# One block for the four stages of a transformer layer kernel, with the last turn of attention beside the first experts

## The chip, the cores and the metric

One Trainium2 chip, all eight of its cores. Two cores share a batch element of 1024 tokens, and each writes the output of 512 of them. The metric is the time in microseconds of the slowest core; lower is better. Engines are called PE (TensorE), DVE (VectorE), ACT (ScalarE), POOL (GpSimd) and SP (SyncE, which here only starts transfers).

## The reference, cut to what matters

```
x = x + attn_a(layernorm(x))     # 16 heads of 8; weights relu(q k / sqrt(8)), divided by their sum; w_out, residual, layernorm
x = x + ffn(layernorm(x))        # router, top 2 of 8 experts, and 2 shared ones: down(silu(proj) * gate)
x = x + attn_b(layernorm(x))     # state space: convolution, delta, a scan over the tokens for 16 states, skip gate
x = x + ffn(layernorm(x))        # the same experts once more

# the division in attn_a
w = relu(scores)
attn = w / (sum(w, axis=-1) + 1e-6)
```

The tokens of a core are 8 tiles of 128. Its other half (tiles 0 to 3, "chunk 0" of the experts) is computed for the keys, values and the state that reach into its own half (tiles 4 to 7, "chunk 1").

## The kernel before, in words

There are four stages. Each opens its own `nc.Block()`, fills in one program per engine, and closes the block; when a block closes, all engines meet at a barrier before any of them goes on.

**Attention** (`attention`, L150) goes through 64 steps: PE computes scores (L455), ACT and DVE apply the relu and write to `w` (L289, L371), PE sums values (L467) into the PSUM bank `psO`. After eight steps a block of four heads is done: ACT copies `psO` to `oT` (L295), PE turns it with four transposes into `psM` (L474, `turn`), and DVE divides by the sums with three instructions (L380, L382, L386, `normalise`) into `heads`. Seven of the eight turns lie among later steps. The eighth has none behind it: L501 and L502 on PE, L401 on DVE. The chain of the first experts for chunk 0 (`turn_heads` to `parts_out`, `FIRST_CHUNK`, L127) has already run among attention's steps.

**First experts** (`Experts.run(True)`, L740) take 2 chunks of 10 experts. For each one PE computes `psP` and `psG` with three products each (`up`, L934, products at L692), ACT applies silu (L849), DVE multiplies (L894, L899, `hide`), ACT and POOL split the result in a high and a low part (L857, L823), and PE adds it up with three products (`down`, L952). PE's queue begins with `up(0, 0)`, `turn_heads(1)` (L699), `up(0, 1)`, `project_heads(1)` (L709), `up(0, 2)` (L989 to L1001). ACT's begins with `gate(0, 0)`, `heads_out(1)` (L584), `gate(0, 1)`. DVE's begins with `hide(0, 0)`, `hide(0, 1)`, then `out_sum` (L603). Further steps of chunk 1 are placed behind experts of chunk 0 by the table `NEXT`. Beside chunk 1 run the first steps of the state space stage for the other half (`StateSpace.at`, L1238).

**State space** (`StateSpace.run`, L1293): DVE starts with `take` (statistics, L1095 to L1103), POOL takes roots (L1109) and a shift (L1406). ACT makes decays (`decay`, L1439), two of them before it normalises its own half (L1115), whose transposes (L1131) and copy (L1136) stand before decay 3. PE's queue begins with two spreads of a row to 128 partitions (L1549), which DVE's feeds (L1359) read. DVE and ACT then go through 16 units of the other half and 16 of the own one.

**Last experts** (`Experts.run(False)`): one chunk. POOL zeroes `parts` (L562) and then takes the root (L85), DVE computes statistics (L73), waits for the root and normalises four tiles (L88), PE runs 18 warming products on `psC` (L976), turns the normalised tiles (L719), runs 7 more, and routes. The store ends the kernel.

SBUF and PSUM tiles of a stage are given back when it ends; the next one's lie in the same places. The PSUM banks are taken in the order in which the tiles are named.

Of the kernel before, what the change touches and what calls it, by code (L numbers as in the profile page):

```python
# [5 lines left out]
F32 = mybir.dt.float32  # L6
F32R = mybir.dt.float32r
BF16 = mybir.dt.bfloat16
ALU = mybir.AluOpType
# [6 lines left out]
P = 128  # L16
TB = S // P
HALF = S // 2
HALVES = S // HALF
CT = HALF // P  # L20
H, HD = 16, 8
HG = 4
GROUPS = H // HG
# [6 lines left out]
MT = ME // P  # L30
# [110 lines left out]
def attention(nc, k, a, ff):  # L141

    with ExitStack() as ctx:
# [14 lines left out]
        w = sb("w", [P, W_RING, 2, HALF])  # L158
        oT = sb("oT", [P, 2, HALF])
        den, inv_den = sb("den", [P, CT, HG]), sb("inv_den", [P, CT, HG])  # L160
        scores = [pb(f"scores{j}", 2 * HALF) for j in range(RING)]
# [8 lines left out]
        o_copied, o_turned, o_steps, o_done = sem("o_copied"), sem("o_turned"), sem("o_steps"), sem("o_done")  # L170
        block = ctx.enter_context(nc.Block())

# [12 lines left out]
        def wait_split(eng, which, g, half):  # L185

            if (which, g, half) in FIRST:
                eng.wait_ge(first_split, FIRST.index((which, g, half)) + 1)
            else:
                spread = [(COMPACT.index((which, half)), g) in spreads for spreads in SPREAD_SETS].index(True)  # L190
                eng.wait_ge(strips_loaded[spread], len(SPREAD_SETS[spread]) * TERMS * 16)

        @block.sync
# [135 lines left out]
        def _(dve):  # L329
# [43 lines left out]

            step = Chain(o_steps)

            def normalise(b):

                t = psM[:, :].rearrange("p (t h c) -> p t h c", t=CT, h=HG)
                dve.wait_ge(o_turned, b + 1)
                step.did(dve.tensor_scalar(den[:, :, :], t[:, :, :, HD], KERN_EPS, None, ALU.add))  # L380
                step.wait(dve)
                step.did(dve.reciprocal(inv_den[:, :, :], den[:, :, :]))  # L382
                step.wait(dve)
                half, g = b // GROUPS, b % GROUPS
                out = k.heads[:, half * CT:(half + 1) * CT, g * HG * HD:(g + 1) * HG * HD].rearrange("p t (h d) -> p t h d", d=HD)
                dve.tensor_tensor(out, t[:, :, :, 0:HD], inv_den[:, :, :].unsqueeze(3).broadcast_to([P, CT, HG, HD]),  # L386
                                  ALU.mult).then_inc(o_done, 1)

            for m in range(STEPS + 1):
                for q in range(4 * m, 4 * m + 4):  # L390
                    if q < 2 * PAIRS and not ON_ACT[q]:
                        relu(q)
                kind, *what = tasks.get(m - 1, ("",))
                if kind == "turn":
                    normalise(*what)
                if kind == "compact":
                    compact_low(COMPACT.index(tuple(what)))
                for stage in ff.dve_stages:
                    if FIRST_CHUNK[stage] == m:
                        ff.dve_stages[stage](dve, 0)  # L400
            normalise(BLOCKS - 1)  # L401

        @block.tensor
        def _(pe):
# [65 lines left out]

            def turn(b):
                pe.wait_ge(o_copied, b + 1)
                for t in range(CT):
                    mm = pe.transpose(psM[:, t * P:(t + 1) * P], oT[:, b % 2, t * P:(t + 1) * P], k.ident[:, :])  # L474
                mm.then_inc(o_turned, 1)

# [5 lines left out]
            for m in range(STEPS):  # L482
                if m + 1 < STEPS:
                    score(m + 1)
                if m in tasks:
                    pe.wait_ge(*free)
                    kind, *which = tasks[m]
                    if kind == "compact":
                        project_heads(*which).then_inc(projected, 1)
                        free = first_split, len(FIRST) + COMPACT.index(tuple(which)) + 1  # L490
                    elif kind == "turn":
                        turn(*which)
                        turned += 1
                        free = o_done, turned
                    else:
                        if which[0] == "turn_heads":
                            pe.wait_ge(o_done, GROUPS)
                        ff.pe_stages[which[0]](pe, 0)
                        free = release[which[0]]
                values(m)  # L500
            pe.wait_ge(*free)  # L501
            turn(BLOCKS - 1)  # L502

# [14 lines left out]
class Experts:  # L518
# [220 lines left out]

    def run(self, first_done, out=None, beside=None):  # L740


        nc, k, chunks, after_attention = self.nc, self.k, self.chunks, self.after_attention
        with ExitStack() as ctx:  # L744
# [12 lines left out]
            o_copied, o_turned, o_added = sem("o_copied"), sem("o_turned"), sem("o_added")  # L757
            self.o_added = o_added
            block = ctx.enter_context(nc.Block())
            w1, w2 = k.w1_parts, k.w2_parts  # L760
# [66 lines left out]
            def _(pool):  # L827
                if not first_done:
                    self.zero_parts(pool)
                    for stage in self.pool_stages:  # L830
                        self.pool_stages[stage](pool, 0)

                def body(c, s):
# [51 lines left out]
            def _(dve):  # L885
# [29 lines left out]
                if first_done:  # L915
                    hide(0, 0)
                else:
                    self.in_stats(dve, 0)
                    self.in_norm(dve, 0)
# [10 lines left out]
            def _(pe):  # L930
# [58 lines left out]
                if first_done:  # L989
                    up(0, 0)  # L990
                    self.turn_heads(pe, 1)
                    up(0, 1)
                    self.project_heads(pe, 1)
# [61 lines left out]
class StateSpace:  # L1055
# [237 lines left out]
    def run(self):  # L1293
# [3 lines left out]
        with ExitStack() as ctx:  # L1297
# [8 lines left out]
            part = sb("part", [P, PARTS_OUT, MT, HALF])  # L1306
            psD, psX = [pb(f"psD{j}") for j in range(BANKS)], [pb(f"psX{j}") for j in range(5)]
            psT, psC, psL, psZ = psX[0], psX[1:3], psX[1], psX[2:4]
# [12 lines left out]
            y_summed, y_ready, out_done, out_added = sem("y_summed"), sem("y_ready"), sem("out_done"), sem("out_added")  # L1321
            block = ctx.enter_context(nc.Block())
            own = HALVES - 1
# [101 lines left out]
            def _(act):  # L1425
# [24 lines left out]

                act.wait_ge(k.neg_a_ready, 1)
                for j in range(len(UNITS) * MT):
                    if j == AT_DECAY["normalise"]:
# [31 lines left out]
            def _(dve):  # L1485
# [13 lines left out]
                def scan(i):  # L1499
                    n = UNITS[i][1]  # L1500
                    for e in range(MT):
# [9 lines left out]
                        if not OUT_ON_POOL[n]:  # L1511
                            dve.wait_ge(walked, j + 1)
                            dve.wait_ge(c_loaded[n % ROWS], (n // ROWS + 1) * 16)
                            dve.tensor_tensor(part_place(n)[:, e], state[:, i % SSM_RING, e], c_all[:, n % ROWS], ALU.mult).then_inc(dve_out, 1)

                self.take(dve, own)
                dve.wait_ge(self.xT_ready, 1)
# [139 lines left out]
def build_program(nc, a, out):  # L1657
    with ExitStack() as ctx:
# [63 lines left out]

        k.consts_total, k.ffn_weights_total, k.ssm_weights_total = 5 * 16, 7 * 16, 14 * 16
        with ExitStack() as ff1_place:
            ff1 = Experts(nc, k, ff1_place, "ffn1", 0, HALVES, True)
            with ExitStack() as early:
                load_weights(early)
                attention(nc, k, a, ff1)
            ssm = StateSpace(nc, k, ff1_place, ff1)
            ff1.run(True, beside=ssm)  # L1730
            ssm.run()
# [56 lines left out]
```

## Time and profile before

| what | us |
|---|---|
| three runs | 337.73, 337.93, 338.08 (median 337.93) |
| the profiled execution, its own time | 338.3 |
| its span on the slowest core (7) | 336.5 |
| spans of the eight cores | 334.0 to 336.5 |
| busy on core 7: PE, DVE, ACT, POOL | 298.0, 236.1, 215.5, 148.0 |

A timeline row says when an instruction started on the slowest core (us from the span's start), how long it took, and in brackets how long its engine had been idle and what ended that. PE matmuls are pipelined: the next one starts before the one in front of it has ended. "PEq" or "POOLq" as the releaser is another engine's sequencer, which at these places is the barrier between two blocks.

### The profile page before, as it was taken

Reading aid. Unit: us, or ns where it says so; the run is one execution under the profiler, and the core shown is the slowest. Engines: PE = TensorE matmul, PEld = TensorE weight load, DVE = VectorE, ACT = ScalarE, POOL = GpSimd, SP = SyncE. Lnnn points to the kernel's source line nnn. Section 1 sums busy time; section 2 is a strip of 40 time slices with the busy share of each in tenths; the row PEclk is TensorE's granted clock in tenths of the full one; section 3 lists DMA queues with packets and bytes.
Section 4 is the critical chain, followed back from the end, with each engine's and each line's share of the span. In section 5 each row is a group of like instructions: output and inputs, shape, how many; then the busy total and the mean of one; then the engine's idle time right before and its main releaser. Section 6 shows DMA issues by size and latency. Waiting matters only on the chain. (4 is left out here: it accounts for less than half of the span.)

```text
span 336.5 us, 5070 instructions; the slowest of 8 cores (334.0 to 336.5 us)
## 1 busy us (share of the span) xinstructions
PE 298.0 (89%) x1565; PEld 147.1 (44%) x1565; DVE 236.1 (70%) x492; ACT 215.5 (64%) x401; POOL 148.0 (44%) x122
## 2 busy tenths in 40 slices
PE   7999999999999997989889976984839999988995
PEld 3532222222324224657656542332335555456673
DVE  4587868768777782797563158967895999766564
ACT  1368677876888794534443282999797999502652
POOL 3100007992140000764384142997667998410661
PEclk9999999999999999999999995798567999999998
DMA  5033329440000000000000040264303353000001
GB/s 141 0 93 105 97 50 283 104 117 2 2 0 2 0 3 1 1 2 0 0 2 0 1 118 15 64 109 110 102 16 79 76 112 94 0 2 0 1 2 31
DMA packets 15772, 16.29 MB, mean 48 GB/s; under 512 B 4225, under 2 KB 9922, under 8 KB 15746
## 3 DMA queue, kind: packets, MB, share of 16 engines
q1 hardware_dynamic: 15026, 15.31, 17.9%
q10 hardware_dynamic: 720, 0.66, 0.8%
q8 instruction: 13, 0.21, 0.3%
q14 instruction: 13, 0.11, 0.1%
HBM read 11.90 MB, written 0.39 MB: 37 GB/s over the span
## 5 line engine op out<-in xcount | busy, mean ns | idle before, releaser
L289 ACT ACTIVATE att_w<-att_scores 128x512 f32<-128x512 f32 x151 | 80.0, 609 | 21.9 <-PE att_scores L455 21.6
L371 DVE TENSOR_SCALAR att_w<-att_scores 128x512 f32<-128x512 f32 x105 | 68.3, 687 | 21.7 <-PE att_scores L455 19.4
L823 POOL TENSOR_TENSOR ffn_hidden_low<-ffn_hidden,ffn_hidden_high 128x512 fp32r<-128x512 f32 (+1 forms) x30 | 37.3, 1251 | 83.9 <-ACT ffn_hidden_high L857 83.9
L467 PE MATMUL att_psO<-att_w,att_v_in 128*32 128x512 f32 x512 | 70.7, 604 | 3.3 <-issue 3.3
L1377 POOL TENSOR_TENSOR ssm_part<-ssm_state,ssm_c_all 128x1024 f32<-128x1024 f32 x15 | 35.4, 2363 | 9.7 <-DVE ssm_state L1510 7.3
L455 PEld LDWEIGHTS att_scores<-att_q,att_k 32*128 32x128 f32 x256 | 13.0, 181 | 53.7 <-issue 52.7
L894 DVE TENSOR_TENSOR ffn_silu<-ffn_silu,ffn_psC 128x512 f32<-128x512 f32 (+1 forms) x26 | 16.7, 644 | 25.3 <-PE ffn_psC L950 23.3
L455 PE MATMUL att_scores<-att_q,att_k 32*128 32x512 f32 x256 | 33.7, 495 | 0.8 <-ACT att_v_in L282 0.4
L849 ACT ACTIVATE ffn_silu<-ffn_psP 128x512 f32<-128x512 f32 (+1 forms) x32 | 18.2, 574 | 23.5 <-PE ffn_psP L692 23.4
L1643 PE MATMUL ssm_psX<-ssm_part,ident 128*128 128x512 f32 x60 | 31.7, 623 | 0.0
L1229 POOL TENSOR_TENSOR ssm_feed<-ssm_dx,ssm_b_all 128x1024 f32<-128x1024 f32 x12 | 28.1, 2365 | 3.9 <-DVE ssm_feed L1496 2.5
L857 ACT CAST ffn_hidden_high<-ffn_hidden 128x512 fp32r<-128x512 f32 (+1 forms) x32 | 18.9, 593 | 11.3 <-DVE ffn_hidden L899 10.3
L1448 ACT ACTIVATE ssm_scaled<-ssm_dx_turned,ssm_b_columns 128x256 f32<-128x256 f32 x56 | 23.8, 495 | 2.0 <-PE ssm_psX L1592 2.0
L1592 PEld LDWEIGHTS ssm_psX<-ident,ssm_scaled 128*128 128x128 f32 x112 | 14.9, 153 | 21.5 <-issue 11.1
L1592 PE MATMUL ssm_psX<-ident,ssm_scaled 128*128 128x128 f32 x112 | 18.7, 296 | 6.1 <-ACT ssm_scaled L1448 6.0
L899 DVE TENSOR_TENSOR ffn_hidden<-ffn_silu,ffn_psG 128x512 f32<-128x512 f32 (+1 forms) x32 | 20.8, 653 | 4.2 <-PE ffn_psG L692 3.4
L1496 DVE SCALAR_TENSOR_TENSOR ssm_feed<-ssm_psD,ssm_feed 128x512 f32<-128x512 f32 x32 | 20.3, 685 | 4.6 <-ACT ssm_psD L1439 4.6
L1439 ACT ACTIVATE ssm_psD<-ssm_suffix,neg_a 128x512 f32<-128x512 f32 x32 | 20.4, 680 | 4.9 <-PEq L744 3.1
L467 PEld LDWEIGHTS att_psO<-att_w,att_v_in 128*32 128x32 f32 x512 | 11.9, 108 | 21.1 <-issue 11.8
L252 POOL TENSOR_TENSOR xn<-xn,b_out 128x1024 f32<-128x1024 f32 x1 | 2.4, 2383 | 41.7 <-DMA part_rows<-in_part_rows 41.7
L1510 DVE TENSOR_TENSOR_SCAN ssm_state<-ssm_suffix,ssm_carry,ssm_psX 128x512 f32<-128x512 f32 x14 | 17.8, 1278 | 3.1 <-PE ssm_psX L1592 2.8
L1510 DVE TENSOR_TENSOR_SCAN ssm_state<-ssm_dx,ssm_carry,ssm_psX 128x512 f32<-128x512 f32 x14 | 17.9, 1279 | 2.3 <-PE ssm_psX L1592 1.8
(248 smaller groups left out, 524.5 us busy)
## 6 DMA issues: line engine op xcount, KB each, us to landing
ssm_c_all<-bc_rows SPq DMA_DIRECT2D x16, 256.0 KB, 4.2
ssm_b_all<-bc_rows SPq DMA_DIRECT2D x12, 256.0 KB, 4.9
att_k<-att_two_terms SPq DMA_DIRECT2D x28, 64.0 KB, 2.1
att_q<-att_two_terms SPq DMA_DIRECT2D x28, 64.0 KB, 2.1
w<-in_fc SPq DMA_DIRECT2D x1, 1024.0 KB, 8.7
x<-in_x SPq DMA_DIRECT2D x2, 256.0 KB, 5.1
w<-in_fc SPq DMA_DIRECT2D x1, 512.0 KB, 6.2
conv_w<-in_conv_w SPq DMA_DIRECT2D x1, 512.0 KB
```

Source lines behind the costliest of these rows:

```text
L289: act.activation(w[:, u % W_RING, j], scores[u % RING][:, halves[j]], ACT.Relu, scale=SCALE).then_inc(act_relu, 1)
L371: dve.tensor_scalar(w[:, u % W_RING, j], scores[u % RING][:, halves[j]], SCALE, 0.0, ALU.mult, ALU.max).then_inc(dve_relu, 1)
L455: pe.matmul(scores[u % RING][:, halves[j]], qk["k"][r, g, kt * P:(kt + 1) * P], qk["q"][r, g, halves[half]], start=True, stop=True).then_i ...
L467: mm = pe.matmul(psO[j * STRIP:(j + 1) * STRIP, :], v_in[:, kt, (g * HG + j) * VW:(g * HG + j) * VW + STRIP], w[:, (2 * m + j // 2) % W_RI ...
L823: eng.tensor_tensor(hidden_low[:, n % RING_H, cols], hidden[:, n % RING_H, cols], hidden_high[:, n % RING_H, cols].bitcast(F32), ALU.subtr ...
L899: dve.tensor_tensor(hidden[:, n % RING_H, cols], silu[:, s % 2, cols], psG[s % 2][:, cols], ALU.mult).then_inc(hidden_ready, 1)
L1229: pool.tensor_tensor(self.feed[:, i % SSM_RING], self.dx[:, :, cols], b, ALU.mult).then_inc(self.pool_feed, 1)
L1377: pool.tensor_tensor(part_place(n), state[:, OWN_AT[n] % SSM_RING], c, ALU.mult).then_inc(pool_out, 1)
L1448: ins = act.mul(scaled[:, place % 2, t], dx_turned[:, t], b_columns[:, t, n:n + 1])
L1510: dve.tensor_tensor_scan(state[:, i % SSM_RING, e], decay_place(i, e)[0], made, carry[:, n, e:e + 1], ALU.mult, ALU.add).then_inc(walked, 1)
L1592: mm = pe.transpose(psF[e][:, t * P:(t + 1) * P], scaled[:, place % 2, t, e * P:(e + 1) * P], k.ident[:, :])
L1643: mm = pe.matmul(psY[e][:, :], k.ident[:, :], part_place(n)[:, e], start=False, stop=(n == MN - 1))
```

## The change

Everything is put in one block, opened once in `build_program`. Each stage adds its engine programs to it, so no barrier stands between stages. What the barriers had held is held by waits on semaphores: the state space stage's ACT waits for the last copy of `psO`, its DVE for the last addition to `x`, the last experts' DVE for the last addition of the state space stage. `oT`, `den` and `inv_den` of attention lie where they outlive it. In the state space stage the five banks `psX` are taken ahead of the three banks `psD`.

The last turn and normalisation leave attention's end. PE's new order is `up(0, 0)`, last turn, `up(0, 1)`, a wait for the normalised heads, `turn_heads(1)`, `project_heads(1)`, `up(0, 2)`. DVE's is `hide(0, 0)`, last normalisation, `hide(0, 1)`. ACT's order is the same. In the last experts POOL zeroes `parts` behind the root, not ahead of it.

```
@@ attention
-        oT = sb("oT", [P, 2, HALF])
-        den, inv_den = sb("den", [P, CT, HG]), sb("inv_den", [P, CT, HG])
+        oT, den, inv_den = k.oT, k.den, k.inv_den
-        block = ctx.enter_context(nc.Block())
+        block = k.block
...
-            normalise(BLOCKS - 1)
...
             pe.wait_ge(*free)
-            turn(BLOCKS - 1)
+        def last_turn(pe):
+            turn(pe, BLOCKS - 1)
+        def last_normalise(dve):
+            normalise(dve, BLOCKS - 1)
+        def last_heads(pe):
+            pe.wait_ge(o_done, BLOCKS)
+        return last_turn, last_normalise, last_heads
@@ Experts.run
-            block = ctx.enter_context(nc.Block())
+            block = k.block
+            last_turn, last_normalise, last_heads = last_block or (None, None, None)
...
                 if not first_done:
-                    self.zero_parts(pool)
                     for stage in self.pool_stages:
                         self.pool_stages[stage](pool, 0)
+                    self.zero_parts(pool)
...
                 if first_done:
                     hide(0, 0)
+                    last_normalise(dve)
                 else:
+                    dve.wait_ge(k.out_added, MT)
                     self.in_stats(dve, 0)
...
                 if first_done:
                     up(0, 0)
+                    last_turn(pe)
+                    up(0, 1)
+                    last_heads(pe)
                     self.turn_heads(pe, 1)
-                    up(0, 1)
                     self.project_heads(pe, 1)
@@ StateSpace.run
-            psD, psX = [pb(f"psD{j}") for j in range(BANKS)], [pb(f"psX{j}") for j in range(5)]
+            psX, psD = [pb(f"psX{j}") for j in range(5)], [pb(f"psD{j}") for j in range(BANKS)]
-            block = ctx.enter_context(nc.Block())
+            k.out_added = out_added
+            block = k.block
...
                 act.wait_ge(k.neg_a_ready, 1)
+                act.wait_ge(self.experts.o_copied, self.experts.chunks + 1)
...
+                dve.wait_ge(self.experts.o_added, self.experts.chunks + 1)
                 self.take(dve, own)
@@ build_program
+        k.block = ctx.enter_context(nc.Block())
         with ExitStack() as ff1_place:
             ff1 = Experts(nc, k, ff1_place, "ffn1", 0, HALVES, True)
+            k.oT, k.den, k.inv_den = (ff1_place.enter_context(nc.sbuf_tensor("att_" + n, s, F32)) for n, s in (
+                ("oT", [P, 2, HALF]), ("den", [P, CT, HG]), ("inv_den", [P, CT, HG])))
             with ExitStack() as early:
                 load_weights(early)
-                attention(nc, k, a, ff1)
+                last_block = attention(nc, k, a, ff1)
             ssm = StateSpace(nc, k, ff1_place, ff1)
-            ff1.run(True, beside=ssm)
+            ff1.run(True, beside=ssm, last_block=last_block)
```

## Rows read from the trace of the kernel before

**Rows 1.** First line of the profile page

```profile
span 336.5 us, 5070 instructions; the slowest of 8 cores (334.0 to 336.5 us)
```

**Rows 2.** Timeline of core 7, attention's end and first experts: start us, us, instruction [idle before]

```profile
128.82 0.59 ACT L295 COPY att_oT<-att_psO 128x512 f32<-128x512 f32 x1 [1.14 <-PE att_psO L467]
...
129.56 0.63 PE L474 MATMUL att_psM<-ident,att_oT 128*128 128x128 f32 x4 [0.77 <-ACT att_oT L295]
130.22 0.17 DVE L380 TENSOR_SCALAR att_den<-att_psM 128x16 f32<-128x16 f32 x1 [2.53 <-PE att_psM L474]
...
130.72 0.29 DVE L386 TENSOR_TENSOR heads<-att_psM,att_inv_den 128x128 f32<-128x128 f32 x1
...
131.48 0.47 PE L692 MATMUL ffn_psP<-ffn_xnT_high,w_high 128*128 128x512 f32 x1 [1.30 <-PEq L143]
...
132.46 0.60 ACT L849 ACTIVATE ffn_silu<-ffn_psP 128x512 f32<-128x512 f32 x1 [3.05 <-PE ffn_psP L692]
...
132.95 0.60 PE L699 MATMUL ffn_psX<-ident,heads 128*128 128x128 f32 x4
...
133.59 0.59 ACT L584 COPY ffn_headsT<-ffn_psX 128x512 f32<-128x512 f32 x1 [0.53 <-PE ffn_psX L699]
...
133.63 0.69 DVE L899 TENSOR_TENSOR ffn_hidden<-ffn_silu,ffn_psG 128x512 f32<-128x512 f32 x1 [2.62 <-PE ffn_psG L692]
...
134.78 1.05 PE L709 MATMUL ffn_psY<-w_out,ffn_headsT 128*128 128x128 f32 x8
135.06 0.69 DVE L899 TENSOR_TENSOR ffn_hidden<-ffn_silu,ffn_psG 128x512 f32<-128x512 f32 x1 [0.73 <-PE ffn_psG L692]
...
135.59 0.48 PE L692 MATMUL ffn_psP<-ffn_xnT_high,w_high 128*128 128x512 f32 x1
...
135.95 0.69 DVE L603 TENSOR_TENSOR ffn_y<-ffn_psY,xn 128x512 f32<-128x512 f32 x1 [0.20 <-PE ffn_psY L709]
```

**Rows 3.** Timeline of core 7, first experts' end and start of the state space stage

```profile
206.44 0.87 DVE L1095 BATCH_NORM_STATS2 ssm_stats<-x 128x6 f32<-128x128 f32 x4 [0.32 <-PEq L744]
...
206.59 5.50 PE L1549 MATMUL ssm_psX<-low,ident 96*128 96x512 f32 x6 [2.30 <-PEq L744]
...
210.10 1.66 ACT L1115 ACTIVATE ssm_xr<-x,ssm_shift,ssm_roots 128x128 f32<-128x128 f32 x4 [2.32 <-POOL ssm_shift L1406]
...
213.58 8.05 ACT L1439 ACTIVATE ssm_psD<-ssm_suffix,neg_a 128x512 f32<-128x512 f32 x13
```

**Rows 4.** Timeline of core 7, state space stage's end and start of the last experts

```profile
298.18 0.52 POOL L562 MEMSET ffn_parts<- 128x512 bf16 x1 [8.04 <-POOLq L1297]
298.21 0.87 DVE L73 BATCH_NORM_STATS2 ffn_in_stats<-x 128x6 f32<-128x128 f32 x4 [0.32 <-PEq L1297]
...
298.37 4.04 PE L976 MATMUL ffn_psC<-spread,ident_b 128*128 128x512 bf16 x18 [1.20 <-PEq L1297]
...
299.79 1.02 POOL L85 TENSOR_TENSOR ffn_in_rstd<-ffn_in_var_eps,minus_half 128x4 f32<-128x4 f32 x1 [1.09 <-DVE ffn_in_var_eps L79]
300.85 1.12 DVE L88 TENSOR_SCALAR ffn_xn<-x,ffn_in_moments,ffn_in_rstd 128x128 f32<-128x128 f32 x4 [1.14 <-POOL ffn_in_rstd L85]
...
302.25 0.60 PE L719 MATMUL ffn_psX<-ident,ffn_xn 128*128 128x128 f32 x4
```

**Rows 5.** Source view of line 88: ns min/median/max, first and last start us

```profile
L88 DVE TENSOR_SCALAR ffn_xn<-x,ffn_in_moments,ffn_in_rstd x12: 334/341/1324, 101.3 to 301.6; 128x128 f32<-128x128 f32 x12
```

**Rows 6.** Timeline of core 7 at two overlapping instructions of the first experts

```profile
145.91 1.29 POOL L823 TENSOR_TENSOR ffn_hidden_low<-ffn_hidden,ffn_hidden_high 128x512 fp32r<-128x512 f32 x1
146.07 1.21 DVE L88 TENSOR_SCALAR ffn_xn<-x,ffn_in_moments,ffn_in_rstd 128x128 f32<-128x128 f32 x1
```

**Rows 7.** Timeline of core 6, attention's end and first experts

```profile
129.73 0.29 DVE L386 TENSOR_TENSOR heads<-att_psM,att_inv_den 128x128 f32<-128x128 f32 x1
...
136.55 0.69 DVE L603 TENSOR_TENSOR ffn_y<-ffn_psY,xn 128x512 f32<-128x512 f32 x1 [0.20 <-PE ffn_psY L709]
```

**Rows 8.** Windows view of core 6: busy us (x) of PE, PEld, DVE, ACT, POOL, clock, DMA

```profile
131.50:134.90 3.40, 3.40 (x12) 2.72 (x11) 0.69 (x1) 1.35 (x3) 0.00 (x0) 0.50 0.01 2
```

More of the change, by code:

```diff
@@ L191, in wait_split, with normalise, turn @@
                 eng.wait_ge(strips_loaded[spread], len(SPREAD_SETS[spread]) * TERMS * 16)
+        step = Chain(o_steps)
+        def normalise(dve, b):
+            t = psM[:, :].rearrange("p (t h c) -> p t h c", t=CT, h=HG)
+            dve.wait_ge(o_turned, b + 1)
+            step.did(dve.tensor_scalar(den[:, :, :], t[:, :, :, HD], KERN_EPS, None, ALU.add))
+            step.wait(dve)
+            step.did(dve.reciprocal(inv_den[:, :, :], den[:, :, :]))
+            step.wait(dve)
+            half, g = b // GROUPS, b % GROUPS
+            out = k.heads[:, half * CT:(half + 1) * CT, g * HG * HD:(g + 1) * HG * HD].rearrange("p t (h d) -> p t h d", d=HD)
+            dve.tensor_tensor(out, t[:, :, :, 0:HD], inv_den[:, :, :].unsqueeze(3).broadcast_to([P, CT, HG, HD]),
+                              ALU.mult).then_inc(o_done, 1)
+        def turn(pe, b):
+            pe.wait_ge(o_copied, b + 1)
+            for t in range(CT):
+                mm = pe.transpose(psM[:, t * P:(t + 1) * P], oT[:, b % 2, t * P:(t + 1) * P], k.ident[:, :])
+            mm.then_inc(o_turned, 1)
         @block.sync
@@ L372, in relu @@
                                   ALU.mult, ALU.max).then_inc(dve_relu, 1)
[L374 to L387, printed above, removed]
             for m in range(STEPS + 1):
@@ L394, in _ @@
                 if kind == "turn":
-                    normalise(*what)
+                    normalise(dve, *what)
                 if kind == "compact":
@@ L469, in values @@
                 mm.then_inc(valued, 1)
[L471 to L475, printed above, removed]
             release = {"turn_heads": (ff.headsT_ready, 1), "project_heads": (ff.y_taken, 1), "turn_xn": (ff.xn_low_ready, 1),
@@ L491, in _ @@
                     elif kind == "turn":
-                        turn(*which)
+                        turn(pe, *which)
                         turned += 1
@@ L738, in turn_parts, with run @@
         mm.then_inc(self.parts_turned, 1)
-    def run(self, first_done, out=None, beside=None):
+    def run(self, first_done, out=None, beside=None, last_block=None):
         nc, k, chunks, after_attention = self.nc, self.k, self.chunks, self.after_attention
@@ L757, in run @@
             o_copied, o_turned, o_added = sem("o_copied"), sem("o_turned"), sem("o_added")
-            self.o_added = o_added
-            block = ctx.enter_context(nc.Block())
+            self.o_added, self.o_copied = o_added, o_copied
+            block = k.block
+            last_turn, last_normalise, last_heads = last_block or (None, None, None)
             w1, w2 = k.w1_parts, k.w2_parts
```

## The prediction, made before the change was run

> **What bounds the kernel now.** I read the profile's page first: the slowest core spans 336.5 us [rows 1]. Its chain of waits reaches back only to the warming products of the last experts, started at 298.37 [rows 4], so no one engine sets the whole; the change has to be followed where the stages meet. There the timeline shows what each engine waited for.
>
> At attention's end the chain is serial: ACT's copy ends at 129.41, PE's turn starts at 129.56, DVE's division runs from 130.22 to 131.01, and PE's first expert product starts at 131.48 after 1.30 us of idling for the barrier [rows 2]. ACT's copy starts when the last value product ends, so the products of attention are over at 128.8: PE could start on the experts 2.7 us earlier.
>
> At the second meeting DVE stands still for 0.32 us between its last addition and its statistics, PE for 2.30 us, but PE's spreads are not what comes late: ACT waits 2.32 us for POOL's shift, which follows from DVE's statistics, and after its own normalisation runs 13 decays back to back (0.62 us each) [rows 3]. So DVE's statistics, POOL, ACT set this meeting, and then ACT alone for a while.
>
> At the third DVE again stands still for 0.32 us, and the chain is statistics, POOL's root (to 300.81), DVE's normalisation (300.85 to 301.97), PE's turn at 302.25. That turn is 0.28 us late because the 18 warming products, started at 298.37, are still running [rows 4].
>
> **Barriers two and three, removed.** A DVE instruction that waits for its own engine starts about 0.05 us after the end of the one before: the divisions' three start 0.50 us from first to last and take 0.17 and about 0.25 us of it [rows 2]. So 0.32 becomes 0.05, a gain of 0.27 us on DVE at each.
>
> Second meeting: POOL, ACT and the decays follow DVE, so they gain the 0.27. PE's first spreads start some 2 us sooner, so DVE's feeds no longer wait for them; but decays 2 and 3 stand in ACT's queue behind the normalisation and gain no more than it does, and ACT is continuous from then on. PE's spreads leave the way for the transposes a little sooner. I take **0.3 us**; ends: 0 if ACT's 2.32 us wait goes to something new, 0.8 if DVE's lead (about 1.2 us at the second feed) is kept by POOL's feeds.
>
> Third meeting: with 0.27 on DVE and PE's warming products begun about 1 us sooner, the turn would come 0.5 us sooner. But POOL's zeroing of `parts` (0.52 us) moves from beside DVE's statistics, where it cost nothing, to directly behind the root, where DVE's normalisation starts 0.04 us later [rows 4]. How that pair gets on is shown by the same line elsewhere: a tile takes 341 ns in the median and 1324 at most [rows 5], and 1210 ns where POOL's L823 had started 0.16 us before it; both then end within 0.08 us of each other [rows 6]. So DVE's instruction sits until POOL's ends. If the zeroing blocks as L823 does, it costs 0.5 us. I take 0.45, as that pair is the nearest, and the net is **0.05 us**; ends: 0 and 0.5. The zeroing is needed only much later, by the shares, and costs nothing there.
>
> The Trainium skill says (SBUF — State Buffer, section "Who interferes with whom") that a DVE instruction in a two-port mode and a GpSimd instruction exclude each other for a whole instruction, whichever was issued first going first, and that `tensor_scalar` can enter such a mode. By that rule the third meeting nets 0 if the zeroing is issued first and 0.5 if the normalisation is. The trace agrees as far as it goes, with 1210 ns beside 341, but there POOL's instruction also reads.
>
> **Attention's end.** Worked out from 128.8, with distances of [rows 2]. From PE's first product to `turn_heads` is 1.47 us (131.48 to 132.95). From `turn_heads` to `project_heads` is 1.83, of which 1.47 are again an `up`, so four transposes hold the queue for 0.36. `up(0, 0)` then runs 128.80 to 130.27, the last turn (its `oT` was ready at 129.41) to 130.63, `up(0, 1)` to 132.10. On DVE the first `hide` comes 2.15 us after the first product (133.63 less 131.48): 130.95 to 131.64. The turn has landed 0.66 after its start (129.56 to 130.22), at 130.93, so it isn't waited for. The division takes 0.79 (130.22 to 131.01): to 132.47. PE waits 0.4 us for it. This is the new wait, and behind it in PE's queue is all of the rest. `turn_heads` starts at 132.5, ACT's copy 0.64 later (132.95 to 133.59) and takes 0.59: to 133.73. PE, which before had `up(0, 1)` to fill this, is idle for 0.9 us, and projects at 133.77; `up(0, 2)` follows 0.81 later (134.78 to 135.59), at 134.58 against 135.59: PE gains 1.0.
>
> ACT has `gate(0, 1)` (0.60) behind that copy, so silu ends at 134.33 and the second `hide` runs 134.36 to 135.05 against 135.06 to 135.75 before; then `out_sum` starts at 135.08 against 135.95: DVE gains 0.87. ACT's own queue gains about 0.6, but POOL's first low part is due only after `up(0, 3)`. Afterwards every step of chunk 1 hangs on DVE's `out_sum`, so I take DVE's: **0.9 us**. Ends: 0.4, if ACT's 0.6 is what is left after a collision of normalisation and POOL as in [rows 6] falls out worse; 1.4, if the first `hide`, which came 0.4 us later behind its `up` than the second did (that `up` began 1.47 before `project_heads`, at 133.31, and 135.06 is 1.75 behind it), loses that lag. The row does not say what it is, so I keep it.
>
> The other edits (where `oT` lies, the order of the PSUM banks, the waits for `o_copied`, `o_added`, `out_added`) add waits on things that the same engine did just before, 0.05 us each, counted above. Transfers: none added or moved; SP's first one of each stage waits for data anyway.
>
> **Sum.** 0.9 + 0.3 + 0.05 = 1.25, rounded up to 1.3 for the barriers' smaller idlings. The profiled execution took 338.3 us; its own forecast is 337.0 with a span of 335.2. It lies 0.4 above the median of three runs, 337.93; on that the forecast is **336.6 us**, 0.4% faster. What the measurement can tell apart is about 0.2%, or 0.7 us.
>
> **Rivals.**
> Larger gain: the zeroing doesn't block (it reads nothing) and the lag of the first `hide` goes. Adds 0.45 and 0.4 and some of POOL's lead: 2.2 us, 335.7. For it: PE and DVE both have slack at these places. Against: L88's 1210 ns. Chance 0.19.
>
> Swallowed: the time returns as other waits in the first experts, where DVE and POOL block each other for up to a whole instruction, 1.3 us [rows 6], or leaving one program for the next costs as much as the barriers did. Gain 0.3, 337.6. For it: the three engines gain unlike amounts (1.0, 0.9, 0.6). Chance 0.20.
>
> Slower: PE's clock. On core 6 PE idled at attention's end as on core 7, and its granted clock then fell to 1.2 GHz; 131.5 to 134.9 ran at 0.50 [rows 8]. From the division to `out_sum` this took 6.82 us (129.73 to 136.55) [rows 7] against 5.23 (130.72 to 135.95) [rows 2]: one such fall costs 1.6 us. The change removes the idling there, which speaks for a gain, but makes another before the last experts' turn: the warming products end at about 301.2, the turn comes at about 302.2. If the clock falls behind it, where PE then works almost without a pause, one fall gives 338.2; two make the kernel slower: 339.8. It decides when more than 2.0 us are lost. Against: in the profile 1.20 us of idling ahead of the warming products [rows 4] brought no fall. Chance 0.06 for two, counted as slower.
>
> The Trainium skill says (TensorE: Matmul & The Clock Gate, "What's actually happening") that the slow clock is the default and work releases it. Core 6 agrees: its clock came back once PE worked.
>
> **How the numbers follow.** Forecast (gain 0.7 to 1.7): 0.55. With the larger gain, faster is 0.74; same is 0.20; slower 0.06. The range runs from 335.4 (the larger gain and 0.3 more) to 338.0, which takes in the swallowed case and one with a fall of the clock nearly whole; about 0.15 is left out.
>
> **What would show it.** Attention's end: PE's first expert product at the end of the last values, about 0.4 us of PE idling before `turn_heads` and 0.9 before `project_heads`, `out_sum` 6.3 us behind ACT's last `oT` copy's start (7.1 before). Second meeting: decays 0 and 1 before DVE's statistics, ACT's wait for the shift still there and longer. Third: the first of the four normalisations at 0.8 us in place of 0.34. Wrong would be: the second stretch of decays not nearer to DVE's last addition; PE waiting for something other than the division; a clock of 0.5 in the experts.

## The result, and the profile after

The changed kernel takes 335.44 us (median of 4 runs, 334.85 to 335.81) beside 337.83 (337.42 to 338.08) for the kernel before on the same chip: ratio 0.9929, 95% interval 0.9911 to 0.9947, a gain of 2.4 us or 0.7%. A second set on another chip, beside the experiments, gave 0.9931 (0.9909 to 0.9952). The forecast was 336.6, a gain of 1.3. In `e6_fill`, `e12_project_early` and `e8_warm0` some cores ran with a lower clock from the state space stage on, and beside them some cores of the kernel before did too, so for these three only stages are compared, on the cores that kept their clock, and no total.

Page of the changed kernel, first line (before: [rows 1]):

```profile
span 334.0 us, 5032 instructions; the slowest of 8 cores (331.3 to 334.0 us)
```

Timeline of core 2 at attention's end and in the first experts; the columns are start us, us, instruction, [idle before it <- what ended the idling]. It answers to [rows 2]; `ffn_psP` and `ffn_psG` name the two halves of an expert's first product, L210 is the last turn, L708 `turn_heads`, L718 `project_heads`, L910 a `hide`, L612 `out_sum`.

```profile
129.82 0.51 PE L701 MATMUL ffn_psP<-ffn_xnT_high,w_high 128*128 128x512 f32 x1
...
129.93 0.59 ACT L315 COPY att_oT<-att_psO 128x512 f32<-128x512 f32 x1 [1.14 <-PE att_psO L471]
...
131.33 0.60 PE L210 MATMUL att_psM<-ident,att_oT 128*128 128x128 f32 x4
131.62 0.69 DVE L910 TENSOR_TENSOR ffn_hidden<-ffn_silu,ffn_psG 128x512 f32<-128x512 f32 x1 [2.82 <-PE ffn_psG L701]
...
132.72 0.29 DVE L204 TENSOR_TENSOR heads<-att_psM,att_inv_den 128x128 f32<-128x128 f32 x1
...
133.17 0.60 PE L708 MATMUL ffn_psX<-ident,heads 128*128 128x128 f32 x4
133.81 0.59 ACT L593 COPY ffn_headsT<-ffn_psX 128x512 f32<-128x512 f32 x1 [2.38 <-PE ffn_psX L708]
134.29 0.60 ACT L860 ACTIVATE ffn_silu<-ffn_psP 128x512 f32<-128x512 f32 x1
...
134.45 1.16 PE L718 MATMUL ffn_psY<-w_out,ffn_headsT 128*128 128x128 f32 x8 [0.68 <-ACT ffn_headsT L593]
...
134.93 0.69 DVE L910 TENSOR_TENSOR ffn_hidden<-ffn_silu,ffn_psG 128x512 f32<-128x512 f32 x1 [1.92 <-ACT ffn_silu L860]
...
135.71 0.69 DVE L612 TENSOR_TENSOR ffn_y<-ffn_psY,xn 128x512 f32<-128x512 f32 x1
```

The new order is there. PE starts expert 0 at 129.82, 0.11 us before ACT's copy starts, and the turn follows at 131.33 and the division at 132.23 to 133.01. PE does not wait for the division: `turn_heads` goes out right behind expert 1's product, 3.24 us behind the copy's start. It is close, as the division ends at 133.01 and `turn_heads` starts at 133.17. `out_sum` starts 5.78 us behind the copy; before it was 7.13 (135.95 less 128.82, [rows 2]). Two things separate this from the forecast of 6.26. The first `hide` is 1.80 us behind PE's first expert product, not 2.15 as in [rows 2], so the division is done in time; and that product starts 0.11 us ahead of the copy, where 0.02 was forecast. PE idles 0.68 us for ACT's second copy and not the 0.9 expected, but that gains nothing: from `turn_heads` to `project_heads` it is 1.28 us, and 1.27 were forecast.

The second meeting, core 2, against [rows 3]:

```profile
203.02 0.69 ACT L1456 ACTIVATE ssm_psD<-ssm_suffix,neg_a 128x512 f32<-128x512 f32 x1
204.65 0.69 ACT L1456 ACTIVATE ssm_psD<-ssm_suffix,neg_a 128x512 f32<-128x512 f32 x1 [0.94 <-DVE ssm_suffix L1234]
...
205.52 0.41 DVE L923 TENSOR_TENSOR x<-x,ffn_psP 128x256 f32<-128x256 f32 x1
205.96 0.87 DVE L1110 BATCH_NORM_STATS2 ssm_stats<-x 128x6 f32<-128x128 f32 x4
...
209.62 1.65 ACT L1130 ACTIVATE ssm_xr<-x,ssm_shift,ssm_roots 128x128 f32<-128x128 f32 x4 [4.28 <-POOL ssm_shift L1423]
...
213.07 8.03 ACT L1456 ACTIVATE ssm_psD<-ssm_suffix,neg_a 128x512 f32<-128x512 f32 x13
```

DVE's statistics start 0.03 us behind its last addition (205.52 and 0.41 make 205.93) instead of 0.32, two decays have already run (203.02 and 204.65), and ACT's wait for the shift is still there and longer, 4.28 in place of 2.32. The 13 decays start 7.55 us behind that addition's start (7.54 on most cores); before it was 7.86 (213.58 in [rows 3], less 205.72 for the addition there).

The third, core 2, against [rows 4]:

```profile
294.33 1.51 DVE L1563 TENSOR_TENSOR x<-x,ssm_psD 128x512 f32<-128x512 f32 x2 [0.46 <-PE ssm_psD L1673]
295.17 3.83 PE L989 MATMUL ffn_psC<-spread,ident_b 128*128 128x512 bf16 x17
295.94 0.87 DVE L73 BATCH_NORM_STATS2 ffn_in_stats<-x 128x6 f32<-128x128 f32 x4
...
298.48 0.53 POOL L571 MEMSET ffn_parts<- 128x512 bf16 x1
298.57 1.11 DVE L88 TENSOR_SCALAR ffn_xn<-x,ffn_in_moments,ffn_in_rstd 128x128 f32<-128x128 f32 x4 [1.13 <-POOL ffn_in_rstd L85]
299.74 0.65 PE L728 MATMUL ffn_psX<-ident,ffn_xn 128*128 128x128 f32 x4 [0.74 <-DVE ffn_xn L88]
```

The four normalisations take 1.11 us, as before (1.12), although POOL's memset started 0.09 us ahead of them and runs 0.44 us into them. Taken one by one they show that the memset is not without effect; the same core and line, with narrower windows of the timeline:

```profile
298.57 0.52 DVE L88 TENSOR_SCALAR ffn_xn<-x,ffn_in_moments,ffn_in_rstd 128x128 f32<-128x128 f32 x1 [1.13 <-POOL ffn_in_rstd L85]
```

```profile
298.83 0.85 DVE L88 TENSOR_SCALAR ffn_xn<-x,ffn_in_moments,ffn_in_rstd 128x128 f32<-128x128 f32 x3
```

The first takes 0.52 us in place of 0.34 and ends 0.08 us behind the memset's end, on all eight cores. But the second starts 0.26 us behind the first, as before, while the memset still runs, and takes 0.34. So the four together lose nothing. PE is done warming and waits 0.74 us for DVE; the turn is 5.41 us behind the start of DVE's last addition.

Each core was then cut at the starts of the same six instructions. Means over the 8 cores of one profile, us:

| stretch | before | after |
|---|---|---|
| start to the last `oT` copy | 128.52 | 128.62 |
| last `oT` copy to `out_sum` | 7.33 (7.13 on seven cores, 8.71 on core 6) | 5.79 |
| `out_sum` to the last addition of the first experts | 69.76 | 69.69 |
| that addition to the 13 decays | 7.82 (7.67 to 7.86) | 7.54 |
| the 13 decays to the state space stage's last addition | 81.68 | 81.47 |
| last addition to the turn of the last experts | 5.94 (5.86 to 6.02) | 5.41 |
| that turn to the end | 34.24 | 34.29 |

The seven sum to the mean spans, 335.3 and 332.8. So the gain sits in the three meetings, 1.35 (1.54 with core 6), 0.28 and 0.53 us, and nowhere is it given back. The 0.2 us of the state space stage is not read as a gain: within one profile that stretch differs by up to 2.4 us among the cores (80.4 to 82.8 before).

### The profile page after: what moved, and what is told of

It is laid out like the page before. It is cut to its first block and busy times, and to the rows that moved or that the text cites. A ratio compares the mean times of both kernels' runs of the same rounds, so it can differ in the third digit from the quotient of the medians.

```text
span 334.0 us, 5032 instructions; the slowest of 8 cores (331.3 to 334.0 us)
## 1 busy us (share of the span) xinstructions
PE 296.7 (89%) x1558; PEld 146.6 (44%) x1565; DVE 236.0 (71%) x492; ACT 214.9 (64%) x401; POOL 148.0 (44%) x122
## 5 line engine op out<-in xcount | busy, mean ns | idle before, releaser
L1663 PE MATMUL ssm_psX<-ssm_part,ident 128*128 128x512 f32 x60 | 31.0, 610 | 0.0
L910 DVE TENSOR_TENSOR ffn_hidden<-ffn_silu,ffn_psG 128x512 f32<-128x512 f32 (+1 forms) x32 | 20.8, 653 | 5.6 <-PE ffn_psG L701 2.8
```

Of the source, the lines that this page charges most:

```text
L910: dve.tensor_tensor(hidden[:, n % RING_H, cols], silu[:, s % 2, cols], psG[s % 2][:, cols], ALU.mult).then_inc(hidden_ready, 1)
L1663: mm = pe.matmul(psY[e][:, :], k.ident[:, :], part_place(n)[:, e], start=False, stop=(n == MN - 1))
```

## The experiments

**The barriers alone.** `e1_old_order` keeps one block but undoes the move:

```diff
+            normalise(dve, BLOCKS - 1)
...
             pe.wait_ge(*free)
+            turn(pe, BLOCKS - 1)
...
                     up(0, 0)
-                    last_turn(pe)
-                    up(0, 1)
                     last_heads(pe)
                     self.turn_heads(pe, 1)
+                    up(0, 1)
                     self.project_heads(pe, 1)
```

> One block, but the last turn and the last division stand at attention's end again, and PE goes through the experts' first work in the old order (up 0, turn_heads, up 1, project_heads). Left of the change are the barriers alone. Theory (the second and third meeting gave 0.3 and 0.5 us, the move gave most of the 1.35 us at attention's end): gain over the kernel before of 0.8 us for the two later meetings plus about 0.4 for the barrier between the division and PE's first expert product, so 1.2 us, 336.6 us. Rival (the barriers gave it all, the move nothing): 335.4 us as the changed kernel. It also decides on the lag of the first hide behind PE's first expert product: 2.15 us before, 1.80 after. If it was the start of a block, it is 1.80 here; if it was the order of PE's work, 2.15.

Measured: 335.86 us, ratio 0.9916 (0.9894 to 0.9938). From the copy to `out_sum` it takes 5.64 to 5.68 us on all cores, less than the 5.79 of the changed kernel. The rival was right, the theory wrong: the move gives nothing here, it costs 0.13 us at this place (the totals can't tell that apart). Timeline of core 2 of this kernel, columns as above:

```profile
128.07 0.59 ACT L315 COPY att_oT<-att_psO 128x512 f32<-128x512 f32 x1 [1.14 <-PE att_psO L472]
...
128.80 0.63 PE L210 MATMUL att_psM<-ident,att_oT 128*128 128x128 f32 x4 [0.77 <-ACT att_oT L315]
...
129.18 0.48 PE L703 MATMUL ffn_psP<-ffn_xnT_high,w_high 128*128 128x512 f32 x1
...
129.96 0.29 DVE L204 TENSOR_TENSOR heads<-att_psM,att_inv_den 128x128 f32<-128x128 f32 x1
...
130.67 0.60 PE L710 MATMUL ffn_psX<-ident,heads 128*128 128x128 f32 x4
...
130.97 0.69 DVE L912 TENSOR_TENSOR ffn_hidden<-ffn_silu,ffn_psG 128x512 f32<-128x512 f32 x1 [0.72 <-PE ffn_psG L703]
...
132.50 1.05 PE L720 MATMUL ffn_psY<-w_out,ffn_headsT 128*128 128x128 f32 x8
...
133.73 0.69 DVE L614 TENSOR_TENSOR ffn_y<-ffn_psY,xn 128x512 f32<-128x512 f32 x1
```

PE idles 0.77 us for the copy, but after that without a barrier it starts expert 0 right behind the turn's four transposes, 0.38 us on, while DVE divides. The division is hidden in the old order too, once nothing stops PE. `turn_heads` is 2.60 us behind the copy, against 3.24 in the changed kernel, where a whole expert's product stands ahead of the turn. And the first `hide` is 1.79 us behind the first product: the lag of 0.35 us belonged to the start of a block, not to the order of PE's work.

**The barriers one by one.** `e10_barrier_1` is `e1_old_order` with the block closed and a new one opened ahead of the first experts; `e2_barrier_2` and `e3_barrier_3` are the changed kernel with the same at the second and the third meeting:

```diff
-        k.block = ctx.enter_context(nc.Block())
+        first_blocks = ExitStack()
+        k.block = first_blocks.enter_context(nc.Block())
...
+        first_blocks.close()
+        k.block = ctx.enter_context(nc.Block())
```

> e1_old_order with one barrier put back where the first one was, between attention with its last division and the first experts. Theory (the first barrier alone cost 1.4 to 1.5 us, the move of the last turn nothing): from ACT's last oT copy to out_sum 7.1 us in place of 5.66, the first hide 2.15 us behind PE's first expert product in place of 1.79, and 1.4 us more than e1_old_order in all: 337.2 us, ratio 0.998. Rival (the first block's end costs less, as the other two did with 0.3 and 0.5, and the rest of e1's gain comes from elsewhere): 6.2 us and a ratio of 0.995.

> The changed kernel with one barrier put back, between the first experts and the state space. Theory: the 13 decays come 0.3 us later behind DVE's addition (7.85 us in place of 7.54), the other meetings stay, so 335.7 to 335.8 us. Rival (what a merged block gains here is lost again in the state space): 335.4 us.

> The changed kernel with one barrier put back, between the state space and the last experts; the zeroing stays behind the root. Theory (the zeroing blocks nothing, and what the third meeting gave is the barrier alone): from DVE's addition to PE's turn 5.9 us in place of 5.41, 335.9 us. Rival (something else of the third meeting, as the zeroing's new place, gave the half microsecond): 5.4 us, 335.4 us.

Measured: `e10_barrier_1` 336.79 us, ratio 0.9965 (0.9947 to 0.9984). Copy to `out_sum` takes 7.11 to 7.17 us on six cores, as in the kernel before, so this barrier costs 1.47 us, as the theory had it, and the `hide` lags its product by 2.13 us again (131.36 and 133.49 on core 3). On cores 2 and 7 the stretch takes 8.69 and 8.71: their clock fell. Windows of core 2, columns us, busy us (x) of PE, PEld, DVE, ACT, POOL, granted clock, DMA:

```profile
130.00:132.00 2.00, 1.38 (x5) 1.18 (x6) 0.15 (x1) 0.41 (x1) 0.00 (x0) 0.86 0.00 0
132.00:134.00 2.00, 2.00 (x8) 1.60 (x8) 0.68 (x1) 0.48 (x2) 0.00 (x0) 0.50 0.00 0
```

It is what core 6 showed before [rows 7, 8]. In the eleven profiles without this barrier no core shows it at this place. Why one or two cores do and the others don't stays open. `e2_barrier_2` took 336.02 us (0.9918, 0.9893 to 0.9944): addition to decays 7.59 to 7.86, and with the decays themselves, to ACT's next table load, 15.86 to 15.92 in place of 15.58 on every core (the kernel before: 15.84 to 15.92), so 0.3 us. `e3_barrier_3` took 336.36 us (0.9932, 0.9909 to 0.9956): 5.87 us on five cores and 6.02 on three (before: 5.86 on four and 6.02 on four), so 0.46 or 0.6 us. On its core 2 L88 starts 4.53 us behind the last addition in place of 4.24, and the turn another 0.17 later, as the warming products still run. The intervals of these totals overlap, so what each barrier costs is read from the stretches, which hardly differ among the cores. With each barrier put back its stretch is what it was before, so the other edits of the change weigh nothing there.

**The zeroing.** `e4_zero_reads` writes the zeros with an instruction that reads:

```diff
-                    self.zero_parts(pool)
+                    pool.tensor_tensor(self.parts[:, :, :], k.heads[:, 0:CT], k.heads[:, 0:CT], ALU.subtract).then_inc(self.parts_zeroed, 1)
```

> The changed kernel, with the zeroing of parts behind the root as a tensor_tensor subtraction of two equal operands that reads SBUF (128x512), in place of a memset. Theory (a POOL instruction that reads SBUF keeps DVE's normalisation from running beside it, a memset does not): one of the four L88 takes 1.2 us or more in place of 0.34, PE's turn of the last experts comes 0.8 to 1.2 us later, 336.2 to 336.6 us. Rival (POOL's instruction behind the root blocks DVE in neither form): 335.4 us and four L88 in 1.1 us.

Measured: 336.69 us, ratio 0.9941 (0.9919 to 0.9964), the turn 6.12 us behind the addition on all cores, 0.71 later. Timeline of its core 2:

```profile
297.67 1.04 POOL L842 TENSOR_TENSOR ffn_parts<-heads 128x512 bf16<-128x512 f32 x1
297.73 1.83 DVE L88 TENSOR_SCALAR ffn_xn<-x,ffn_in_moments,ffn_in_rstd 128x128 f32<-128x128 f32 x4 [1.13 <-POOL ffn_in_rstd L85]
```

And by narrower windows, as above:

```profile
297.73 1.06 DVE L88 TENSOR_SCALAR ffn_xn<-x,ffn_in_moments,ffn_in_rstd 128x128 f32<-128x128 f32 x1 [1.13 <-POOL ffn_in_rstd L85]
```

```profile
298.72 0.85 DVE L88 TENSOR_SCALAR ffn_xn<-x,ffn_in_moments,ffn_in_rstd 128x128 f32<-128x128 f32 x3
```

The four normalisations take 1.83 us in place of 1.11. The first again ends 0.08 us behind POOL's instruction (298.79 and 298.71), but now the second starts only 0.98 us behind the first, when POOL's is over. That is the difference: beside the memset DVE goes on to the second while POOL is busy, beside the subtraction it does not. The size was under what was expected (0.8 to 1.2 us), with a POOL instruction of 1.04 us and not 1.3.

Two things were changed at once, though, the reading and the length (1.04 us, not 0.53). The memset ended 0.44 us behind the first one's start and the second would end only at 0.60, so a short hold could pass unseen. That a memset of 1.04 us would cost nothing either is not shown.

**The order of PE's work.** `e5_gate_first` moves ACT's silu of expert 1 ahead of its second copy (`gate(0, 1)` above `heads_out(1)`).

> The changed kernel, with ACT's silu of expert 1 ahead of its copy of the turned heads. Theory (out_sum stands in DVE's queue behind the second hide, which waits for that silu, which waits on ACT behind the copy): the second hide 0.8 us sooner, out_sum 5.4 us behind the oT copy in place of 5.78, 335.1 us. Rival (the experts' chunk 0 is bound by PE from there on, so DVE's earlier out_sum is handed back by out_sum to the last addition being 0.4 longer): 335.4 us.

Measured: 336.10 us, ratio 0.9941 (0.9919 to 0.9964). The second `hide` comes 1.1 us sooner (3.9 us behind the copy, not 5.0), and `out_sum` not at all (5.79). The theory missed, and the rival's time held without its reason, as nothing was gained that could be handed back: `out_sum` waits for the projection as well, and starts 1.26 or 1.27 us behind its first product in both kernels. In the changed kernel the second `hide` and the projection are done at nearly the same time, so to speed up one of them alone gives nothing.

`e9_weave` cuts expert 0's product in two and gives the copy's 0.7 us to the first half:

```diff
-                    up(0, 0)
+                    up(0, 0, "p")
                     last_turn(pe)
-                    up(0, 1)
+                    up(0, 0, "g")
                     last_heads(pe)
                     self.turn_heads(pe, 1)
+                    up(0, 1)
                     self.project_heads(pe, 1)
...
-                    hide(0, 0)
                     last_normalise(dve)
+                    hide(0, 0)
```

> The order of PE's work at attention's end cut finer: the silu half of expert 0's product while ACT copies oT, then the last turn, the other half, turn_heads, expert 1, project_heads; DVE does the last division ahead of the first hide. Theory (the chain copy, turn, division, turn_heads sets this stage, and PE's products belong in its gaps): the turn 0.75 us behind the start of ACT's copy, the division done 1.4 us after the turn's start, turn_heads 2.3 us behind the copy (2.60 in e1_old_order, 3.24 in the changed kernel), out_sum at 5.2, so 0.5 to 0.6 us less than the changed kernel: 334.9 us. Rival (PE's total of work, and not this chain, sets the pace afterwards): out_sum 0.5 sooner, but out_sum to the last addition longer by as much, 335.4 us.

Measured: 335.76 us beside 335.95 for the changed kernel on the same chip, ratios 0.9927 (0.9908 to 0.9946) and 0.9931. Copy to `out_sum` takes 5.32 us on all cores, 0.47 less, and from there to the last addition 69.72, so nothing of it is handed back in the experts. The two totals do not tell 0.47 us apart; it is shown by the stretch alone.

> The changed kernel itself, on the chip of this call, so that the others stand beside it: ratio 0.993 to the kernel before.

Two more ask what sets the pace behind it. `e6_fill` moves the first half of expert 2's product between `turn_heads` and `project_heads` of the changed kernel; `e12_project_early` goes on from `e9_weave` with `up(0, 1, "p")`, `project_heads`, `up(0, 1, "g")` and `out_sum` ahead of the second `hide`.

> The changed kernel, with the first half of PE's product for expert 2 put between turn_heads and project_heads, where PE idles 0.68 us for ACT's copy of the turned heads. out_sum stays where it is (5.8 us behind the oT copy), PE's later products come 0.7 us sooner. Theory (after attention's end the steps of chunk 1 that hang on out_sum set the pace, not PE): from out_sum to DVE's last addition 69.7 us as before, 335.4 us, ratio 0.993. Rival (PE's total of work sets the pace): that stretch becomes 69.0 us, 334.8 us, ratio 0.991.

> e9_weave, with project_heads between the two halves of expert 1's product and out_sum ahead of the second hide on DVE: project_heads 3.6 us behind the oT copy in place of 4.15, out_sum 4.85 in place of 5.32, the second hide 0.9 us later; PE's total is the same. Theory (the chain through out_sum sets the pace): out_sum to the last addition stays 69.7 us, the ratio is 0.15% under e9_weave's. Rival (PE and the hides set the pace): that stretch becomes 70.2 us or more and the time is e9_weave's or worse.

Measured, on four cores each: with `e6_fill` PE's gap is closed, `out_sum` at 5.79 and 69.70 us from there on. PE's 0.68 us buys nothing. With `e12_project_early` `out_sum` is at 4.85, and the stretch behind it grows to 70.16 to 70.33: the two make 75.06 us, `e9_weave`'s 75.04. So the chain through `out_sum` sets the pace down to about 5.3 us behind the copy; below that something else does. It may be the second `hide`, which stands behind `out_sum` there and comes 1.14 us later than in `e9_weave` (5.57 us behind the copy, not 4.43); this was not tried.

**The warming products.** `e8_warm0` sets `WARM` from 18 to 0.

> The changed kernel without the 18 warming products before the last experts' turn. It prices PE's clock at the third meeting: PE then idles 5 us ahead of the turn. Theory (such idling brings the clock down to 1.2 GHz, as the 1.3 us at attention's end did on core 6 of the kernel before): the granted clock shows 0.5 somewhere behind 299 on all cores, from the turn to the end 36 us or more in place of 34.3, 337 us or more. Rival (a few microseconds of idling here cost nothing, since DVE and not PE sets the pace of routing): 34.3 us, 335.4 us.

Measured, on the six cores that kept their clock in the state space stage: on all of them PE idles 4.7 us and then runs at the lower of its two clocks, 1.2 GHz. On cores 2 and 5 the turn to the end takes 36.4 us in place of 34.29, 2.1 us more, and on cores 3, 4, 6 and 7 it takes 38.3, so 4.0 us more. Timeline of core 2, and windows of core 2 and then of core 3:

```profile
298.38 1.08 PE L728 MATMUL ffn_psX<-ident,ffn_xn 128*128 128x128 f32 x4 [4.72 <-DVE ffn_xn L88]
```

```profile
298.00:302.00 4.00, 3.62 (x12) 1.93 (x12) 0.93 (x2) 0.58 (x1) 0.00 (x0) 0.50 0.02 4
...
306.00:308.00 2.00, 0.94 (x5) 0.41 (x3) 1.83 (x8) 0.57 (x2) 0.00 (x0) 1.00 0.00 0
```

```profile
300.00:302.00 2.00, 2.00 (x7) 0.94 (x6) 0.69 (x1) 0.59 (x1) 0.00 (x0) 0.50 0.03 8
306.00:308.00 2.00, 2.00 (x5) 1.60 (x6) 1.79 (x6) 0.53 (x1) 0.00 (x0) 0.50 0.00 0
```

The turn takes 1.08 us instead of 0.65. Core 2 is back at full clock in the stretch from 306 to 308, core 3 is not; what decides between the two was not looked for. The theory held, and the slowest cores set the time, so the price of leaving the warming products out is 4.0 us. The 0.74 us of idling that the change leaves there brought no fall on any core compared.

## Why the prediction was right, and where it was off

**Direction and range** held: faster, 335.44 within 335.4 to 338.0, but only 0.04 us inside its low end. The gain is nearly twice the forecast one. What was measured is what the rival "larger gain" (335.7, chance 0.19) described, with both its causes. Of the three terms of the sum one was right and two were too small; that the range still held them is its width, and in part luck.

**Second meeting**, 0.3 forecast: 0.28 to 0.3 measured, both in the change and in `e2_barrier_2`, and for the reason given: DVE's idling went from 0.32 to 0.03 us.

**Third meeting**, 0.05 forecast: 0.53 measured. The part of 0.5 for DVE and the warming products was right in its sum; in pieces it was 0.29 for DVE (0.27 forecast) and 0.17 for the warming products on five cores, 0.33 on three, in `e3_barrier_3` (0.28 read from [rows 4]). The step that failed is "It costs 0.5 us if the zeroing blocks as L823 does; I take 0.45, as that pair is the nearest". The nearest row was of an instruction that reads SBUF and lasts 1.29 us. The prediction had noticed the reading, and still weighed it at nine tenths. Its sign, a first normalisation of 0.8 us, was half right: it took 0.52, held to the memset's end. What failed is that the hold passes on to the next one: it did not, and the term is 0, not 0.45. `e4_zero_reads` shows that with an instruction that reads and lasts 1.04 us it does, and costs 0.71.

The Trainium skill's rule that was cited (SBUF — State Buffer, section "Who interferes with whom") has a DVE instruction in a two-port mode and a GpSimd instruction exclude each other for a whole instruction. The trace agrees beside the subtraction, with 1.83 us and the second normalisation held until POOL is done. Beside the memset it agrees for the first normalisation's end (0.52 us in place of 0.34) and not for the second, which starts while the memset runs; the time of the four, 1.11 us, decides.

**Attention's end**, 0.9 forecast: 1.35 measured. The step that failed is "the row does not say what it is, so I keep it": the lag of 0.4 us of the first `hide` was kept, and went (0.35). The other 0.1 is PE's first product, which came 0.11 us ahead of ACT's copy rather than with it. From the `hide` on every forecast distance was late by 0.43 to 0.48 us (`turn_heads` 3.68 forecast and 3.24 measured behind the copy, `project_heads` 4.95 and 4.52, `out_sum` 6.26 and 5.78). PE's new wait of 0.4 us for the division, which the prediction named as what sets all behind it, was therefore not there.

**Its reason** was off as well, though the sum did not depend on it: "PE could start on the experts 2.7 us earlier" was counted as what the move brings, and the barrier's end was never costed without the move. The distances of [rows 2] had it: in the old order without a barrier the turn stands 0.74 us behind the copy, its transposes hold the queue for 0.36 and `up(0, 0)` for 1.47, which puts `turn_heads` at 2.57 (2.60 measured), against the 3.68 that the forecast worked out for the new order. The 1.47 us that `e10_barrier_1` shows for the barrier is more than the whole gain of this meeting.

**PE's clock**, a rival at 0.06 for the slower side: no fall at either place in the changed kernel. Its price was read at the wrong place: a fall costs 1.6 us at attention's end, but ahead of the last experts' turn it cost 2.1 or 4.0 in `e8_warm0`, so one fall there could already have made the kernel slower. It works the other way: the first barrier brings one on one or two of the eight cores (1.6 us on core 6 before, 1.6 on cores 2 and 7 of `e10_barrier_1`), and the change takes it away. In the profile of before core 6 was not the slowest (335.4 us of 336.5), so there the slower clock set nothing; how often it does in other runs was not separated. Of "swallowed" nothing was seen.

## What to carry to other kernels

Cost the removal of a barrier and a new order separately, each from the rows; here the barriers gave 1.47, 0.3 and 0.5 us, and the reordering cost 0.13 until it was cut finer (then it gave 0.35). In a chain like copy, turn, divide, turn, project, put into PE's queue ahead of each link only as much independent work as fits the gap; here that was 0.7 us, half an expert's product, and a whole one was too much. When a row is used to price a conflict, ask whether it is of the same kind and length of instruction, and look at the instructions one by one: a subtraction that reads cost 0.7 us, a memset held one instruction by 0.18 us and cost nothing, as the next did not wait for it. And compare all cores: the mildest case of the clock's fall was half the price of the worst.

## What the runs showed of the hardware

- A POOL memset of 128x512 bf16 (0.53 us) beside four DVE `tensor_scalar` of 128x128 f32 held the end of the first (0.52 us in place of 0.34) but not the start of the second, and the four took 1.11 us as without it; a POOL `tensor_tensor` of the same output that reads (1.04 us) held the second too and made them 1.83. In both cases the first ended 0.08 us behind POOL's instruction.
- The first DVE instruction behind a barrier came 0.35 us later behind its producer than without a barrier, although DVE had been idle for 2.6 us. What holds it was not tried.
- A barrier at which PE idles 1.3 us brought PE's clock to 1.2 GHz on some cores only, on one of eight in the kernel before and on two of eight in `e10_barrier_1`; 4.7 us of idling in `e8_warm0` did on all six cores that were compared, at a price of 2.1 us on two of them and 4.0 on four.
